# Attention in an fp32 kernel: products of probabilities and values three key tiles at a time

### What does this kernel compute?

```python
def attention(query, key, value, Wq, Wk, Wv, Wo):    # query: layernorm(x)
    q = (query @ Wq.T).reshape(B, L, 16, 32) * 32 ** -0.5
    k = (key @ Wk.T).reshape(B, -1, 16, 32)
    v = (value @ Wv.T).reshape(B, -1, 16, 32)
    scores = sigmoid(einsum('blhd,bshd->bhls', q, k))
    return einsum('bhls,bshd->blhd', scores, v).reshape(B, L, 512) @ Wo.T

x = x + attention(layernorm(x), ctx, ctx, ...)       # x: (16, 224, 512), ctx: (16, 750, 512)
x = x + experts(layernorm(x), ...)                   # top-1 of 8 experts, 512 -> 2048 -> 512
```

### What does the change do?

`attend` is called for three steps in a row, behind every third step from step 4 on (steps 0 to 2 behind step 4, 3 to 5 behind step 7, and so on); the last three follow the 24 steps and the first piece of the next batch's key projection. The probabilities have five buffers. The scratch for descriptors of dynamic DMAs is set to 8192 bytes.

```diff
+    PV, PB = 3, 5
...
-        probs = sb("probs", [P, 3, 4, L])
+        probs = sb("probs", [P, PB, 4, L])
...
-                nc.scalar.activation(probs[0:SP, i % 3].rearrange("p (a h) l -> p a (h l)", a=2),
+                nc.scalar.activation(probs[0:SP, i % PB].rearrange("p (a h) l -> p a (h l)", a=2),
                                      ps_s[0:SP, i % 2, :, 0:2 * L], ACT.Sigmoid).then_inc(probs_ready, 1)
...
-                              probs[0:SP, i % 3, j, :], start=(t == 0), stop=(t == NS - 1))
+                              probs[0:SP, i % PB, j, :], start=(t == 0), stop=(t == NS - 1))
...
-                    if i >= 2:
-                        attend(b, i - 2, last)
+                    if i % PV == 1 and i > PV:
+                        for n in range(i - PV - 1, i - 1):
+                            attend(b, n, last)
                 if not last:
                     pe.wait_ge(q_lo, 2 * b + 3)
                     project_k(b + 1, 0, 0)
-                attend(b, NI - 2)
-                attend(b, NI - 1)
+                for n in range(NI - PV, NI):
+                    attend(b, n)
...
-    nc = bacc.Bacc("TRN2", target_bir_lowering=False, num_devices=1)
+    nc = bacc.Bacc("TRN2", target_bir_lowering=False, num_devices=1, dynamic_dma_scratch_size=8192)
```

### What did one profiled run look like?

One profiled execution on the slowest core, in us unless ns is written; L12 is line 12 of the kernel. 1 busy time (PEld: TensorE's weight loads), 2 busy tenths in 40 slices (PEclk: granted clock), 3 DMA queues, 4 the chain that ended last, 5 costly groups with the idle time before them and its releaser, 6 DMA issues. The chain is left out here.

```text
span 1911.8 us, 32721 instructions
## 1 busy us (share of the span) xinstructions
PE 1764.8 (92%) x11760; PEld 1402.0 (73%) x11761; DVE 761.6 (40%) x1585; ACT 768.9 (40%) x1096; POOL 234.9 (12%) x251
## 2 busy tenths in 40 slices
PE   6799999999999999999999999928697998988987
PEld 5577877777777777778777778527586876777876
DVE  4123233243332332432432432238344455353497
ACT  3436345345344353353453443415232333232353
POOL 1011010110110110101101101011202021001023
PEclk9899999999999999999999999858898999998997
DMA  7873553454544634535535444237333344233372
GB/s 261 227 234 87 143 148 90 128 132 116 140 116 111 160 88 123 144 86 142 140 92 139 120 113 112 69 133 238 104 121 107 118 140 164 91 121 120 113 239 71
DMA packets 104239, 255.39 MB, mean 134 GB/s; under 512 B 25009, under 2 KB 25265, under 8 KB 103648
## 3 DMA queue, kind: packets, MB, share of 16 engines
q1 hardware_dynamic: 91232, 223.29, 41.5%
q0 software_dynamic: 12928, 30.90, 5.2%
HBM read 127.47 MB, written 44.15 MB: 90 GB/s over the span
## 5 line engine op out<-in xcount | busy, mean ns | idle before, releaser
L433 ACT ACTIVATE probs<-ps_scores 125x896 f32<-125x896 f32 x384 | 353.1, 920 | 227.2 <-PE ps_scores L817 227.0
L1245 PE MATMUL ps_h<-xs_hl,w_hl 128*128 128x448 f32 (+2 forms) x1536 | 293.0, 351 | 64.7 <-issue 54.3
L1245 PEld LDWEIGHTS ps_h<-xs_hl,w_hl 128*128 128x128 f32 x1536 | 269.8, 207 | 91.5 <-issue 62.6
L817 PEld LDWEIGHTS ps_scores<-q_st,k_st 96*125 96x125 f32 x1536 | 204.1, 191 | 139.9 <-issue 97.3
L817 PE MATMUL ps_scores<-q_st,k_st 96*125 96x224 f32 x1536 | 267.7, 297 | 15.1 <-DMA k_st<-kq_hl 10.6
L1260 PE MATMUL ps_y<-w_hl,hid_hl 128*112 128x512 f32 x1056 | 264.2, 402 | 5.0 <-DVE hid_hl L1162 5.0
L1260 PEld LDWEIGHTS ps_y<-w_hl,hid_hl 128*112 128x112 f32 x1056 | 185.1, 178 | 61.5 <-DVE hid_hl L1162 5.9
L1162 DVE TENSOR_TENSOR w_hl<-w_raw,w_hl 128x1024 fp32r<-128x1024 f32 x128 | 153.5, 1240 | 151.5 <-ACT w_hl L1123 145.2
L835 PE MATMUL ps_o<-probs,v_sb 125*32 125x224 f32 x2304 | 170.1, 368 | 0.5 <-DVE o_hl L498 0.5
L1134 ACT ACTIVATE hid<-ps_h,b1s 128x448 f32<-128x448 f32 x128 | 81.2, 636 | 191.9 <-PE ps_h L1245 184.4
L1123 ACT CAST w_hl<-w_raw 128x1024 fp32r<-128x1024 f32 x64 | 67.3, 1052 | 189.9 <-PE ps_y L1260 189.9
(11 more groups left out here) (170 smaller groups left out, 1950.9 us busy)
## 6 DMA issues: line engine op xcount, KB each, us to landing
k_st<-kq_hl SPq DMA_DIRECT2D x768, 93.8 KB, 2.2
w_raw<-w SPq DMA_DIRECT2D x128, 512.0 KB, 4.4
q_st<-kq_hl SPq DMA_DIRECT2D x192, 112.0 KB
slots<-rows POOLq DMA_DIRECT2D x8, 1799.0 KB
ctx_raw<-ctx_t SPq DMA_DIRECT2D x32, 375.0 KB, 4.4
res<-slots SPq DMA_DIRECT2D x8, 903.0 KB, 8.6
x_in<-x SPq DMA_DIRECT2D x16, 448.0 KB, 3.9
x_res<-x SPq DMA_DIRECT2D x16, 448.0 KB, 3.5
```

Of the source, the lines that this page charges most:

```text
L433: nc.scalar.activation(probs[0:SP, i % 3].rearrange("p (a h) l -> p a (h l)", a=2), ps_s[0:SP, i % 2, :, 0:2 * L], ACT.Sigmoid).then_inc(p ...
L817: last = mm(ps_s[0:SP, i % 2, j // 2, (j % 2) * L:(j % 2 + 1) * L], k_st[0:96, g % 2, j, t * SP:(t + 1) * SP], q_st[0:96, j, g, :], start= ...
L1245: last = mm(ps_h[:, f % 4, 0:n_slots], w1_hl[:, c % 2, a, k, m * P:(m + 1) * P], xs_hl[:, d, k, 0:n_slots], start=(k == 0 and n == 0), sto ...
```

### How long did it take before?

| what | us |
|---|---|
| median of 3 runs (lowest to highest) | 1917.52 (1912.23 to 1917.92) |
| span of the profiled execution | 1911.8 |
| TensorE matmuls busy | 1764.8 (92%) |
| ScalarE busy | 768.9 (40%) |
| VectorE busy | 761.6 (40%) |
| GpSimd busy | 234.9 (12%) |
| sigmoids (L433), 384 of them | 353.1 |
| matmuls of scores (L817), 1536 of them | 267.7 |
| matmuls of probabilities and values (L835), 2304 of them with output ps_o | 170.1 |

### What did the forecast say?

TensorE was taken to bound the attention steps: 0.3 us for each of six threes, 1.8 us a batch, times 16 batches, 29 us off 1917.5, plus 4 us for ScalarE waits, gives 1892.5 us. Predicted 1892 us, between 1874 and 1912.

### Faster or slower?

Change in run time: -3.5%.

The changed kernel takes 1846.91 us (median of 4 runs, 1841.9 to 1847.79) beside 1917.72 us (1912.23 to 1919.31) of the kernel before. The ratio is 0.9647, with a 95% interval from 0.9621 to 0.9672: 71 us less. The profiled execution of the kernel before is its fastest run (1912.23 us) and that of the changed kernel one in the middle (1846.92 us), so their spans differ by less, 66.7 us (1911.8 and 1845.1).

What follows compares the result with a forecast made beforehand.

Steps and rivals of the forecast that it cites:

- TensorE bounds the steps, and it is the passages that the change takes away: Attention steps: TensorE's timeline has no gap in a batch; all matmuls stay, two of three passages at product groups go.
- A group followed by another takes 0.39 us in place of 0.52: Groups of eight probability-value matmuls in a row: 0.39 us each when another follows, 0.26 us saved for three.
- The way to the other side: Product groups in a row start no closer than 0.52 us apart; about 0.8 us a batch stalls, 1930 us; slower 0.08.
- Two entries are worth 0.05 us: Passage from scores into a product group: two entries fewer per three steps add 0.05 us of gain.
- In steps 18 to 23 nothing is gained: Steps without projection between: scores wait for sigmoids, TensorE idles about 0.7 us in step 22, last three groups end no earlier.
- The further 0.25 us a batch taken off for ScalarE: Each batch: ScalarE waits for the late groups, a loss of 0.25 us a batch, 4 us in all.
- The loads of keys and the scratch are off the path: Load of keys for steps 12 and 18 and the smaller scratch: held to be off the path, no time counted.

### Why was the prediction too small?

The main cause of the 71 us: TensorE makes 8 visits to its 32-column strips a batch in place of 23, and each visit costs about 0.33 us in passing between whole-array and strip matmuls. With the product made over the whole array (three heads' probabilities left out), which needs no such passage, the batch took 67.4 us in the old order and 68.0 with three steps in a row; with strips the same change of order took it from 74.4 to 70.5 us. The attention phase got 60.8 us shorter by it. The whole-array product also has two instructions in place of eight, which no run separates from the strips. What failed in the prediction is the price of a visit: one term of it was too small and one was left out.

- *TensorE bounds the steps, and it is the passages that the change takes away.* Right. The same 11760 matmuls run, and five buffers and the small scratch alone left the batch at 74.5 us.
- *A group followed by another takes 0.39 us in place of 0.52.* Right: 0.375 in the timeline of after (1.27 us for three, less 0.52, by two), so three groups gained 0.28 us here where 0.26 was forecast. The way to the other side, groups that start no closer than 0.52 us apart and a time of 1930 us, did not come.
- *Two entries are worth 0.05 us.* This term failed. An entry costs 0.09: three matmuls of projection take 0.62 us when products follow and 0.53 when scores follow, so two entries are worth 0.18. The prediction had read the 0.09 itself, from scores ahead of a projection (0.54) and scores ahead of products (0.63), and put 0.05 for two entries without a reason.
- *Left out: the scores behind the products.* The 0.54 us from scores to projection was taken for the scores' own time. It holds 0.10 us of the passage: scores that follow a projection take 0.43. Two of three scores gained that, 0.2 us. The trace of before had it, in the first three steps of each batch, whose scores have no products ahead of them. In all, three steps save 0.64 us (4.87 in place of 5.51) where 0.3 was forecast. Up to the scores of step 17, with five threes made, a batch got 3.2 us shorter; 1.5 was forecast for five.
- *In steps 18 to 23 nothing is gained.* Half right. The wait on a sigmoid in step 22 is there and has its size: its scores start 0.75 us late (0.57 of it recorded as idle) where 0.7 was counted. But from step 17 to the end of the batch 0.8 us were still gained, since five visits at 0.33 us, priced too low as above, are more than the wait. The further 0.25 us a batch taken off for ScalarE was wrong: outside of such waits for sigmoids TensorE had no idle time in the middle batches.
- *The loads of keys and the scratch are off the path.* For the loads true in the middle batches, where TensorE waits for none. In the last one, which has no projections for a next batch to fill the steps, the wait of the scores for keys grew from 2.0 to 3.6 us. Rows of the waits of TensorE in the last batch (us in total, times, longest), before and after:

```profile
PE ps_scores L817 <- DMA k_st<-kq_hl: 2.0, 1, 2.0
```

```profile
PE ps_scores L818 <- DMA k_st<-kq_hl: 3.6, 1, 3.6
```

The scratch had no effect outside the noise: with it and the five buffers alone the kernel took 0.9988 of the time (0.9972 to 1.0003). A part of up to 0.3% stays open.

Forecast were 1.55 us a batch, 25 us in all, for a time of 1892 us. Measured were 4.0 us a batch, 55.9 us in fourteen periods; the start of the phase gave 5.8 more and the end of the last batch gave back 0.9, which makes the 60.8. Some 6 us of the traces' difference lie in the expert phase, which took 646.7 to 657.1 us in four traces with the same instructions in it; they are not explained by the order of the products, and their cause stays open.

### What carries over to other kernels?

Matmuls on strips of the array that alternate with whole-array matmuls paid at both borders here, and on the neighbours, about 0.33 us a visit: count visits, not matmuls, and put the strip work of several steps together as far as the buffers behind it allow. Pairs brought 3.5 of the 4.0 us of threes here. To size such a passage, compare the same group of matmuls with different neighbours in one trace: its time from start to next start may hold a cost that belongs to the group before or behind it.

### What did the runs show of the hardware?

- A visit to the 32-column strips cost about 0.33 us at a granted clock of 1.00 (2.4 GHz): 0.14 at the exit, 0.10 in the scores behind it, 0.09 at the entry. No weights were loaded ahead at either border; scores behind a projection had theirs 0.16 us ahead.
- Float32 and float32r matmuls over the whole array followed each other almost without such a cost: a float32 product and the scores behind it took 0.82 us together, 0.38 + 0.43 by themselves, and its weights were loaded 0.17 us ahead behind a float32r projection.
- Four float32 products of 224 columns side by side on strips took 0.375 us in a row, one float32 product over the whole array 0.38 us: the strips brought four moving operands through in the time of one.
